# An attention and routed-expert kernel: prologue, z transposes, routing indices, weight splits and final norms reordered

**Trace summary.** One profiled execution on the slowest core, in us unless ns is written; L12 is line 12 of the kernel. 1 busy time (PEld: TensorE's weight loads), 2 busy tenths in 40 slices (PEclk: granted clock), 3 DMA queues, 4 the chain that ended last, 5 costly groups with the idle time before them and its releaser, 6 DMA issues. The chain is left out here.

```text
span 1208.9 us, 27610 instructions
## 1 busy us (share of the span) xinstructions
PE 1049.0 (87%) x8003; PEld 915.8 (76%) x8004; DVE 676.7 (56%) x1582; ACT 581.7 (48%) x1417; POOL 623.5 (52%) x871
## 2 busy tenths in 40 slices
PE   0799999999999999999931999999999999999900
PEld 0688788888878888887730899998889999999800
DVE  4455576666667575676733555555545555555562
ACT  2467566665666656666500343434334443434322
POOL 2445667687676868767625234343333434334402
PEclk9999999999999999999965999999999999999955
DMA  9115234342534535234354527236546263622147
GB/s 278 53 53 192 88 127 171 122 157 88 176 137 138 174 89 180 78 132 148 110 199 148 170 36 185 53 63 176 143 133 158 39 165 85 172 58 42 27 148 139
DMA packets 95863, 152.08 MB, mean 126 GB/s; under 512 B 12752, under 2 KB 63312, under 8 KB 95824
## 3 DMA queue, kind: packets, MB, share of 16 engines
q1 hardware_dynamic: 68240, 115.50, 28.6%
q0 software_dynamic: 14448, 21.96, 9.9%
q10 hardware_dynamic: 13136, 14.12, 4.2%
HBM read 86.33 MB, written 65.22 MB: 125 GB/s over the span
## 5 line engine op out<-in xcount | busy, mean ns | idle before, releaser
L588 POOL TENSOR_TENSOR probs<-probs,row_rec 128x512 f32<-128x512 f32 x128 | 132.6, 1043 | 128.5 <-DVE row_rec L796 128.5
L1248 ACT ACTIVATE hid<-hid 128x512 f32<-128x512 f32 x142 | 89.8, 632 | 172.4 <-DVE hid L1311 172.4
L859 DVE TENSOR_REDUCE neg_max<-s_ps 128x4 f32<-128x512 f32 x128 | 82.4, 686 | 157.3 <-PE s_ps L977 157.1
L1369 PE MATMUL yo_ps<-w_hi,hT_hi 128*128 x568 | 165.1, 291 | 2.9 <-issue 1.7
L674 ACT ACTIVATE probs<-s_ps,neg_max 128x128 f32<-128x128 f32 x512 | 147.7, 387 | 38.8 <-DVE neg_max L859 38.8
L1371 PE MATMUL yo_ps<-w_hi,hT_lo 128*128 x568 | 159.5, 281 | 0.0
L1370 PE MATMUL yo_ps<-w_lo,hT_hi 128*128 x568 | 159.2, 280 | 0.0
L200 POOL TENSOR_TENSOR cells<-cells 128x1 f32<-128x1 f32 x194 | 38.0, 196 | 224.0 <-DVE y L1318 98.7
L1243 ACT ACTIVATE hT_hi<-ht_ps 128x512 fp32r<-128x512 f32 x142 | 77.2, 595 | 118.6 <-PE ht_ps L1406 118.6
L1197 POOL DMA_INDIRECT sum_dram<-y,token x71 | 113.2, 1594 | 40.0 <-issue 32.2
L1311 DVE TENSOR_TENSOR hid<-h_ps,b_all 128x512 f32<-128x512 f32 x142 | 98.2, 691 | 60.1 <-PE h_ps L1371 42.6
(11 more groups left out here) (182 smaller groups left out, 2646.9 us busy)
## 6 DMA issues: line engine op xcount, KB each, us to landing
stage<-in_L_ffn_W SPq DMA_DIRECT2D x16, 1024.0 KB, 6.4
w_split<-piece_hi SPq DMA_DIRECT2D x64, 256.0 KB, 2.2
w_split<-piece_lo SPq DMA_DIRECT2D x64, 256.0 KB, 2.4
w_hi<-w_split SPq DMA_DIRECT2D x32, 512.0 KB
w_lo<-w_split SPq DMA_DIRECT2D x32, 512.0 KB
tile<-routed_in ACTq DMA_DIRECT2D x69, 129.0 KB, 2.1
tokens<-in_x SPq DMA_DIRECT2D x8, 512.0 KB, 3.6
x_bo<-in_x SPq DMA_DIRECT2D x8, 512.0 KB, 3.8
```

The source lines that it names most:

```text
L588: pool.tensor_tensor(probs[:, m % 2, a, :, :], probs[:, m % 2, a, :, :], row_rec[:, a, :].unsqueeze(2).to_broadcast([P, GB, P]), ALU.mult) ...
L859: nc.vector.tensor_reduce(neg_max[:, a, :], s_ps[:, a, :, :], AX_X, ALU.max, negate=True).then_inc(maxed, 1)
L1248: nc.scalar.activation(hid[:, 512 * a:512 * a + 512], hid[:, 512 * a:512 * a + 512], ACT.Gelu).then_inc(h_ready, 1)
L1369: mm(out, a_hi, b_hi, start=start, stop=False)
```

**Old kernel.**

| what | value |
|---|---|
| median of 3 runs | 1212.05 us |
| profiled execution, time / span | 1210.67 / 1208.9 us |
| busy: PE, DVE, ACT, POOL | 87%, 56%, 48%, 52% |
| PE busy in 520 to 560 us | 39.72 of 40 us |
| projections of the prologue start | 38.19 us |
| last matmuls of attention's output, x2 added | 608.99, 609.41 us |
| places of the last turn's rows computed in floats | 627.48 us |
| first transpose of the experts' stage | 660.54 us |
| last indirect add issued, first statistics of the tail | 1151.84, 1158.82 us |
| first and last adding store issued | 1179.97, 1187.97 us |

**Task.**

```
def reference(x, ctx_768, ...):            # x (32,128,256), ctx (32,128,192), all fp32
    q, k, v = LN(x) @ Wq, ctx @ Wk, ctx @ Wv          # 16 heads of 64
    x = x + softmax(q k^T / 8) v @ Wo + bo            # per batch row
    z = LN(x)
    top2 of z @ Wg + bg over 8 experts, softmax of the two values
    y_e = gelu(z @ W1[e] + b1[e]) @ W2[e] + b2[e]     # 256 -> 1024 -> 256
    return x + LN(z + sum over the two picked experts of weight * y_e) * gamma + beta
```

**Patch.**

- Prologue: SyncE's queue alone issues the weight and input loads, tokens first. ScalarE takes the high halves of Wq and Wo from GpSimd. Both inputs are transposed first, and the context's projections start before the tokens'. The tokens' statistics go ahead of the context's low halves, and the first residual add moves to step 4.
- TensorE's z transposes in step 4 go behind that step's projections; ScalarE's copies and the order of the ring of four banks follow.
- The last turn's routing indices have a tile of their own (`places_last`). The eight scatters of the turn before are all issued in step 7 of the last turn. The splits of the last turn stand one step earlier from the fourth on. ScalarE makes the last turn's second z rows, VectorE adds beta last, and SyncE writes its padding rows ahead of the last x2 store.
- The final norms run in chains of 2, 3 and 3 turns' rows instead of 4 and 4.

```diff
-TAIL = NG // 2 * GB
+TAIL = (2, 3, 3)
+SPLIT_STEPS_LAST = {0: [0], 1: [1], 2: [2], 4: [3], 5: [4, 5], 6: [6, 7]}
@@ ring_order: z0, z1 stand behind q, k, v
-        if gate and m == Z_STEP:
-            order += ["z0", "z1"]
...
         if ahead or m < CX_STEP:
             order += [f"q{m}", f"k{m}", f"v{m}"]
+        if gate and m == Z_STEP:
+            order += ["z0", "z1"]
@@ SyncE
+            load_x(0)
             load_c(0)
-            load_x(0)
+            for n, src in ((1, Wk), (0, Wv)):
+                sp.dma_start(stage[:, n, 0:INNER], src[0:P, :]).then_inc(w_in[n], 16)
...
+            sp.dma_start(wq_stage..., Wq...).then_inc(w_in[2], 16)
+            sp.dma_start(wo_stage..., Wo...).then_inc(w_in[3], 16)
...
             store_z(NG - 1)
+            pad(sp, 0, E // 2)
             store_x2(NG - 1)
-            pad(sp, 0, E // 2)
@@ GpSimd
-            for n, (hi, src) in enumerate(((wq_hi, wq_stage), (wo_hi, wo_stage))):
-                pool.wait_ge(w_in[2 + n], 16)
-                pool.tensor_scalar(hi..., src, 1.0, 0.0, ALU.mult, ALU.add).then_inc(late_hi, 1)
...
                     if m == RANK_STEP and not is_first(g):
-                        scatter(g - 1 ..., SCATTER_STEPS[m])
+                        scatter(g - 1 ..., ALL_PICKS if is_last(g) else SCATTER_STEPS[m])
...
-                    for n in SPLIT_STEPS.get(m, ()):
+                    for n in (SPLIT_STEPS_LAST if is_last(g) else SPLIT_STEPS).get(m, ()):
                         split(g, n)
...
-            pool.wait_ge(norm_ready, NG + 2)
-            second_rows(NG - 1)
-            add_beta(NG - 1)
-            scatter(NG - 1, ...)
+            number(NG - 1)
+            pool.wait_ge(second_ready, 1)
+            pool.wait_ge(z_ready, NG)
+            scatter(NG - 1, ALL_PICKS)
@@ ScalarE, prologue
             context_hi(-1)
+            weights_hi(1, wk_hi, wk_end)
             tokens_hi(-1)
-            projected(-1, NM - 2)
-            projected(-1, NM - 1)
+            weights_hi(0, wv_hi, wv_end)
+            late_weights_hi(0, wq_hi, wq_stage)
+            keys_and_values(-1, NM - 2)
+            queries(-1, NM - 2)
+            keys_and_values(-1, NM - 1)
+            late_weights_hi(1, wo_hi, wo_stage)
+            queries(-1, NM - 1)
@@ VectorE
-                if not is_first(last):
+                if not is_first(last) and not is_last(last):
                     dve.wait_ge(scattered, (16 * 2 * GB) * last)
-                nc.vector.tensor_copy(places[:, :, :], place_f[:, :, :]).then_inc(places_ready, 1)
+                nc.vector.tensor_copy(places_of(last)[:, :, :], place_f[:, :, :]).then_inc(places_ready, 1)
@@ TensorE
-                    if m == Z_STEP and not is_first(g):
-                        transpose_routed(g)
...
                         project(g, m)
+                    if m == Z_STEP and not is_first(g):
+                        transpose_routed(g)
...
+            drained(pe, -1, ("c0", 0), ("c1", 0))
+            pe.wait_ge(w_ready, 2)
+            project_context(-1, NM - 2)
+            drained(pe, -1, ("x0", 0), ("x1", 0))
+            pe.wait_ge(w_ready, 3)
+            project_tokens(-1, NM - 2)
+            project_context(-1, NM - 1)
+            project_tokens(-1, NM - 1)
             pe.wait_ge(small_in, 64)
...
             pe.wait_ge(w_ready, 4)
@@ second stage, VectorE
             scale(0)
             scale(1)
-            for g in range(NG):
+            for g in range(TAIL[0]):
+                finish(g)
+            scale(2)
+            for g in range(TAIL[0], NG):
                 finish(g)
```

More of the change, by code:

```diff
@@ L51 @@
 CONSTS = 10
-TAIL = NG // 2 * GB
+TAIL = (2, 3, 3)
+TAIL_TILES = max(TAIL) * GB
+assert sum(TAIL) == NG
 TILE_BITS = 7
@@ L64 @@
 SPLIT_STEPS = {0: [0], 1: [1], 2: [2], 5: [3], 6: [4, 5], 7: [6, 7]}
+SPLIT_STEPS_LAST = {0: [0], 1: [1], 2: [2], 4: [3], 5: [4, 5], 6: [6, 7]}
 SCATTER_STEPS = {7: [(0, 0), (0, 1)], 0: [(1, 0), (1, 1)], 1: [(2, 0), (2, 1)], 2: [(3, 0), (3, 1)]}
+ALL_PICKS = [(b, k) for b in range(GB) for k in range(2)]
 def ring_order(start, gate, ahead):
@@ L86, in ring_order @@
             order += [f"q{m}", f"k{m}", f"v{m}"]
+        if gate and m == Z_STEP:
+            order += ["z0", "z1"]
     return order
-PRO = ["c0", "c1", "x0", "x1", "q6", "k6", "v6", "q7", "k7", "v7"]
+PRO = ["c0", "c1", "x0", "x1", "k6", "v6", "q6", "k7", "v7", "q7"]
 FIRST, LATER, LAST = ring_order(True, False, True), ring_order(False, True, True), ring_order(False, True, False)
@@ L306, in attention @@
         place_f = sb("place_f", [P, GB, 2])
-        places = sb("places", [P, GB, 2], U32)
+        places, places_last = sb("places", [P, GB, 2], U32), sb("places_last", [P, GB, 2], U32)
         gap, odds, p_best = sb("gap", [P, GB]), sb("odds", [P, GB]), sb("p_best", [P, GB, 2])
@@ L340, in attention @@
         x2_stored, z_stored, scattered = sem("x2_stored"), sem("z_stored"), sem("scattered")
+        second_ready = sem("second_ready")
         numbered, tables_ready = sem("numbered"), sem("tables_ready")
@@ L362, in earlier, with places_of @@
             return (f"{letter}{(m - by) % NM}{end}", 1 if m < by else 0)
+        def places_of(g):
+            return places_last if is_last(g) else places
         def z_of(g):
@@ L451, in turn @@
                     load_w2(after)
+            load_x(0)
             load_c(0)
-            load_x(0)
+            for n, src in ((1, Wk), (0, Wv)):
+                sp.dma_start(stage[:, n, 0:INNER], src[0:P, :]).then_inc(w_in[n], 16)
+                sp.dma_start(stage[0:DH, n, INNER:], src[P:DC, :]).then_inc(w_in[n], 16)
+                sp.dma_start(stage[DH:P, n, INNER:], src[P:DC, :]).then_inc(w_in[n], 16)
+            sp.dma_start(wq_stage.rearrange("p (k n) -> p k n", k=KD), Wq.rearrange("(k p) n -> p k n", p=P)).then_inc(w_in[2], 16)
+            sp.dma_start(wo_stage.rearrange("p (k n) -> p k n", k=NM), Wo.rearrange("(k p) n -> p k n", p=P)).then_inc(w_in[3], 16)
+            sp.dma_start(bo_all[:, :], bo.rearrange("(a n) -> a n", a=1).to_broadcast([P, D])).then_inc(small_in, 16)
+            sp.dma_start(bg_all[:, :], bg.rearrange("(a n) -> a n", a=1).to_broadcast([P, E])).then_inc(small_in, 16)
+            sp.dma_start(beta_all[:, :], beta.rearrange("(a n) -> a n", a=1).to_broadcast([P, D])).then_inc(small_in, 16)
+            sp.dma_start(wg[:, :, :], Wg.rearrange("(k p) e -> p k e", p=P)).then_inc(small_in, 16)
             sp.wait_ge(const_ready, CONSTS)
@@ L508, in _ @@
             pool.wait_ge(const_ready, CONSTS)
-            for n, (hi, src) in enumerate(((wq_hi, wq_stage), (wo_hi, wo_stage))):
-                pool.wait_ge(w_in[2 + n], 16)
-                pool.tensor_scalar(hi[:, :, :].rearrange("p k n -> p (k n)"), src, 1.0, 0.0, ALU.mult, ALU.add).then_inc(late_hi, 1)
-            pool.wait_ge(small_in, 16 * 4)
             def normalise_in(g):
@@ L525, in residual @@
             def residual(g):
+                if is_first(g):
+                    pool.wait_ge(small_in, 16 * 4)
                 pool.wait_ge(bo_in, 16 * g + 16)
@@ L581, in scatter @@
                     pool.indirect_dma_start(
-                        out=routed_in, out_offset=bass.IndirectOffsetOnAxis(ap=places[:, b, k:k + 1], axis=0),
+                        out=routed_in, out_offset=bass.IndirectOffsetOnAxis(ap=places_of(g)[:, b, k:k + 1], axis=0),
                         in_=z_of(g)[:, b, k, :], in_offset=None).then_inc(scattered, 16)
@@ L598, in turn @@
                         normalise_in(g + 1 if isinstance(g, int) else pool.snap(g + 1))
-                    if m == RESIDUAL_STEP and not is_first(g):
-                        second_rows(g - 1 if isinstance(g, int) else pool.snap(g - 1))
+                    if m == RESIDUAL_STEP:
+                        if not is_first(g):
+                            second_rows(g - 1 if isinstance(g, int) else pool.snap(g - 1))
                         residual(g)
@@ L604, in turn @@
                     if m == RANK_STEP and not is_first(g):
-                        scatter(g - 1 if isinstance(g, int) else pool.snap(g - 1), SCATTER_STEPS[m])
+                        scatter(g - 1 if isinstance(g, int) else pool.snap(g - 1), ALL_PICKS if is_last(g) else SCATTER_STEPS[m])
                     if m in SCATTER_STEPS and m < RANK_STEP and not (isinstance(g, int) and g < 2):
                         scatter(g - 2, SCATTER_STEPS[m])
-                    for n in SPLIT_STEPS.get(m, ()):
+                    for n in (SPLIT_STEPS_LAST if is_last(g) else SPLIT_STEPS).get(m, ()):
                         split(g, n)
             normalise_in(0)
-            residual(0)
             turn(0)
@@ L617, in _ @@
             turn(NG - 1)
-            for m in range(RANK_STEP):
-                if m in SCATTER_STEPS:
-                    scatter(NG - 2, SCATTER_STEPS[m])
-            pool.wait_ge(norm_ready, NG + 2)
-            second_rows(NG - 1)
-            add_beta(NG - 1)
```

(78 more changed lines are left out.)

**Forecast.** TensorE was taken to bound the steady turns, other engines the time around them, DMA the tail. 1212 - 14 (prologue) - 7 (z transposes) + 17 (end of attention) - 4 (tail) = 1204 us, range 1193 to 1212.

**Effect.** Change in run time: -0.42%.

The changed kernel takes 1206.59 us (median of 20 runs, 1201.08 to 1212.8), the kernel before 1211.49 us (20 runs, 1208.32 to 1214.34): ratio 0.9958, 95% interval 0.9947 to 0.9969. The change makes the kernel faster by 0.4%, about 5 us. The profiled execution has a span of 1204.9 us against 1208.9.

What follows compares the result with a forecast made beforehand.

Steps and rivals of the forecast that it cites:

- The late normalisation: End of attention: early split six waits for piece four, last normalisation starts 29 us late, scatters at 660: 17 us lost.
- The lower clock behind the stall: End of attention: matmuls at the lower clock take about 3 us more, with x2 added at about 641 us.
- The prologue: Before the first scores: tokens first in one queue, projections from about 20 us, scores at about 33: 14 us gained.
- The z transposes: Steady turns: behind 3.4 us of projections z should be there, so TensorE's waits shrink: 7 us gained.
- The cautious discount from 9.0 us: Steady turns: of TensorE's 9.0 us of waits for z in seven turns, only 7 us were counted as gained.
- The tail: Final norms: adding stores start 6 us earlier, a gap before the third group takes 2: 4 us gained.
- The rival in which the late normalisation costs 22 us and the gains fail: Whole kernel: prologue gives only 6 us, z wait becomes ring-bank wait, normalisation costs 22; about 1220 us; slower given 0.11.
- the one without a stall: End of attention: the early split does not block; whole kernel about 1172 us; no separate chance given.

**Why the prediction was right, and in which step it was wrong.**

**Main cause of the outcome.** Two gains, 12 us in the prologue and 9 us in the steady turns, were nearly eaten by one loss of 19 us at the end of attention. In the last turn GpSimd's weight split six (of eight, counted from zero) was moved ahead of the last normalisation of probabilities. That split needs a buffer that is free only when SyncE has stored piece four of the split weights, and SyncE stores it only after it has issued the load of the first expert's weights, a chain of DMAs over 30 us (569.6 to 599.5). GpSimd works in order, so the normalisation waited 29.5 us with it, and TensorE's last transposes, the second norm, the routing and the scatters followed. With those two splits put back behind the normalisation the kernel took 1180.5 us instead of 1206.6; with the splits left early and the load issued after the pieces, 1178.9 us; with the early splits alone put into the kernel before, 1226.3 us instead of 1211.1. Three ways, one cause.

The last reciprocals of the probabilities were ready at 579.4 us, and GpSimd stood ahead of the split until 605.38 all the same. The Trainium skill, Perfetto Trace Analysis, section Tensor Engine Instruction, says that ScalarE, VectorE and GpSimd are strictly first in, first out; this trace agrees.

- **The late normalisation, forecast as 29 us late and 17 us lost.** The step was right. The normalisation started 29.5 us behind where it would have stood (609.23 us, against 579.68 with the splits put back). Counted from the last scores, the last scatters started 17.4 us later than before, and the stretch from the last scores to the experts grew from 65.3 to 84.2 us, 18.9 us; the other 1.5 us lie behind the scatters, where the forecast had nothing. Two things make the part lost smaller than the delay. With the splits put back, the splits themselves hold the last scatters until 614.87 us, so the early splits delay these by 24.4 us (to 639.25) and not by 29.5. And in that run the stretch was 59.3 us, 6 us shorter than before: the last routing indices no longer wait 12 us for older scatters. ScalarE's z rows and the late beta changed that stretch too, and no run separates them.
- **The lower clock behind the stall, forecast as 3 us.** From the last transposes to x2 it took 9.7 us (610.32 to 620.00) where the kernel before needed 7.3 (602.08 to 609.41), 2.4 us more. TensorE had run no matmul for 29.66 us. The mean granted clock was 0.71 from 609 to 622 us, against 1.00 in the kernel before (601 to 611 us), and output matmuls of 128x256 followed each other at 0.21 us until 614.6 and at 0.12 after 617: first the level of 1.2 GHz, then that of 2.4.
- **The prologue, forecast as 14 us.** It gave 12.4: scores at 35.09 us, not 33. The order was as forecast, projections from about 20 us (21.29) and Wo's halves last; Wo's high half started at 30.75, behind the copies of the second keys and values. The prologue was not tried alone.
- **The z transposes, put behind the projections, forecast as 7 us.** The stretch of the turns became 9.0 us shorter, and with the transposes alone put back the kernel took 9 us more, with 8.9 us of waits for z. The cautious discount from 9.0 us was not needed.
- **The tail, forecast as 4 us: this step failed.** It held that the adding stores would start 6 us earlier and a gap before the third group take 2 of them. They did start 5.8 us earlier (22.4 us after the last indirect add instead of 28.1), but the span ended only 1.1 us earlier. The gap was mis-sized: from the first adding store to the end it took 33.6 us instead of 28.9, so the gap and the second start of the DMA cost 4.7 us, not 2. Two stores kept the DMA busy until about 1179 us, the third was issued at 1181.22, and the DMA took until after 1183 to get going again. The third store needs only rows of the second chain, which ScalarE normalised from 1169.77 to 1175.78, but VectorE made the third chain's statistics first (1172.05 to 1179.67) and multiplied by gamma only from 1179.70. Finishing the second chain's rows ahead of these statistics was not tried. With the two chains of four put back the ratio to the kernel before was 0.9964 against 0.9958, no difference that these runs resolve. Over all the traces the span ends 55.1 to 57.1 us after the last indirect add with two chains (three kernels) and 54.5 to 56.0 with three (four kernels), on average 1 us less.

The tail of the changed kernel, timeline of GpSimd (the last indirect add, then first, second, third and last adding store), then of ScalarE and VectorE:

```profile
...
1148.94 1.58 POOL L1237 DMA_INDIRECT sum_dram<-y,token  x1 [0.96 <-DVE y L1357]
...
1171.29 0.93 POOL L1267 DMA_DIRECT2D out<-sum_all  x1 [20.78 <-DVE sum_all L1398]
...
1172.42 0.88 POOL L1267 DMA_DIRECT2D out<-sum_all  x1 [0.20 <-issue]
...
1181.22 0.85 POOL L1267 DMA_DIRECT2D out<-sum_all  x1 [7.92 <-DVE sum_all L1398]
...
1187.27 0.85 POOL L1267 DMA_DIRECT2D out<-sum_all  x1 [0.65 <-DVE sum_all L1398]
...
1169.77 6.01 ACT L1327 ACTIVATE sum_all<-sum_all,shift,rstd 128x256 f32<-128x256 f32 x12 [3.63 <-DVE shift L250]
...
1172.05 4.01 DVE L1387 BATCH_NORM_STATS2 stats<-sum_all 128x6 f32<-128x256 f32 x12
...
1179.70 5.77 DVE L1398 TENSOR_TENSOR sum_all<-sum_all,gamma_all 128x1024 f32<-128x1024 f32 x5
...
```

And the windows around the gap (stretch, length, busy time and count of each engine, TensorE's granted clock, DMA share, GB/s):

```profile
...
1175.00:1177.00 2.00, 0.00 (x0) 0.00 (x0) 1.96 (x16) 0.78 (x2) 0.00 (x0) 0.50 1.07 207
...
1177.00:1179.00 2.00, 0.00 (x0) 0.00 (x0) 1.66 (x10) 0.00 (x0) 0.00 (x0) 0.50 0.83 164
...
1179.00:1181.00 2.00, 0.00 (x0) 0.00 (x0) 1.86 (x6) 1.29 (x3) 0.00 (x0) 0.50 0.00 0
...
1181.00:1183.00 2.00, 0.00 (x0) 0.00 (x0) 2.00 (x2) 2.00 (x5) 1.49 (x2) 0.50 0.42 33
...
1183.00:1185.00 2.00, 0.00 (x0) 0.00 (x0) 2.00 (x3) 2.00 (x5) 1.44 (x3) 0.50 0.86 154
...
```

The DMA moves 207 GB/s, then nothing from 1179 to 1181 us, and 33 GB/s from 1181 to 1183 us. The kernel before, with two chains, has such a start once (33 GB/s from 1180 to 1182 us); the changed kernel has two, this one and one from 1171 to 1173 us.

The forecast of 1204 us was 8 us less than before; the medians differ by 4.9 us and the two spans by 4.0. The saving was forecast too high by 1.6 us in the prologue, 1.9 at the end of attention and 2.9 in the tail, and too low by 2 in the z transposes. Only the tail's miss stands out: a stretch of a single trace moves by some 2 us between runs (with only the final norms put back, the stretch from the last scores to the experts took 82.2 us instead of 84.2). The rival in which the late normalisation costs 22 us and the gains fail (1220 us) did not occur, nor the one without a stall (1172 us); the run with the splits put back, 1180.5 us, comes nearest to the second.

**What to carry to other kernels.**

Before moving work earlier on an engine, look up what its buffer waits for, and on which queue that release stands: an early slot in front of critical work is a loss when the release hangs behind a long chain on another engine. Behind the last normalisation a wait of 16 us for the buffer ran mostly beside other work, and the last scatters started 8 us after their indices were ready; one place ahead of the normalisation the wait was 29.5 us, and the last scatters started 24.4 us later still. And when work is split into chains to start a bandwidth-bound tail earlier, the first chunk must last until the next is ready, or the early start mostly buys an idle gap (4.7 of 5.8 us here).

**What the runs showed of the hardware.**

GpSimd and VectorE slowed each other in the old prologue. Timeline of the kernel before:

```profile
...
24.59 1.91 POOL L512 TENSOR_SCALAR w_hi<-probsT 128x2048 fp32r<-128x2048 f32 x1 [0.96 <-DMA probsT<-in_L_xattn_Wo]
...
24.76 1.74 DVE L241 TENSOR_TENSOR tmp<-tmp 128x4 f32<-128x4 f32 x1
...
27.99 2.28 DVE L741 TENSOR_TENSOR w_lo<-probs,w_hi 128x2048 fp32r<-128x2048 f32 x1
...
28.25 6.20 POOL L522 TENSOR_SCALAR tokens<-tokens,rstd,shift 128x256 f32<-128x256 f32 x4 [1.75 <-DVE shift L244]
...
30.20 2.28 DVE L744 TENSOR_TENSOR w_lo<-probsT,w_hi 128x2048 fp32r<-128x2048 f32 x1
...
```

GpSimd's normalisation of four 128x256 tiles took 6.20 us beside two VectorE subtractions of 2.28 us with both inputs in SBUF; in the changed kernel the same four took 2.17 us, though VectorE ran subtractions beside them too (9.06 and 9.91 us, 0.69 us each), with one input in PSUM. The other way round, a VectorE multiply of 128x4 took 1.74 us while GpSimd converted a weight (its like took 0.16). In the old prologue the tokens' transposes followed this normalisation at 34.50 us, so some 4 us of it lay on the path; no term of the prediction named them, and what they alone are worth was not tried. The Trainium skill, GPSIMD Engine Reference, section Specifications, says that GpSimd's access to SBUF is shared with VectorE and contended by VectorE instructions with two SBUF inputs; both traces agree with it.
